# Key sums with row output and turned rows, and B, C and delta products in groups of the array

## The chip, the cores and the metric

One core of one Trainium2 chip runs the whole kernel. The metric is the device time of one execution in microseconds. The kernel before takes 1864.04 us (median of three runs, 1863.55 to 1865.31).

## What is computed

Four sequences of 512 tokens, 512 wide, go through four residual steps, each on the layer norm of the running x:

1. a selective scan (SSM) whose gate comes from x and whose input is a context of 256 columns,
2. a two-layer feed-forward net with ternary weights and inputs rounded to 8 bits, 2048 hidden units,
3. cross attention with 16 heads of 128, in which queries and keys are normed by their root mean square,
4. a mixture of eight experts, two for each token, and a shared expert.

The change touches two places. In the scan:

```
x_dbl  = x_proj_w @ u                      # u: 512 channels x 512 steps; 16 + 16 + 16 rows
dt_lo, Bm, Cm = x_dbl[:16], x_dbl[16:32], x_dbl[32:]
delta  = softplus(dt_proj_w @ dt_lo + dt_proj_b)
state  = state * exp(delta * A) + (delta * u) * B_t;   y_t = sum over n of state * C_t
```

and the norm of the keys, `k * rsqrt(mean(k*k over 128) + eps) * gk`: for every head and token the sum of 128 squares. The kernel folds the factor into the scale of the exponential of the scores.

## The kernel before, in words

The program is written by hand, one instruction stream per engine, ordered by semaphores. Time runs in four parts. First the scan of sequence 0, together with the setup of the ternary weights and 16 of the 32 units of keys (a unit is one pair of heads of one sequence). Then four turns, one for each sequence: a turn has a feed-forward stretch and eight attention groups of two heads each, and under the attention groups of turn b VectorE runs the scan of sequence b + 1. The fourth turn has no scan to feed. At the end come the experts.

**Products of the scan.** `scan_b` on TensorE (L2011) forms B, C and the low-rank input of delta together: for each half j of the 512 steps, four products of 128 x 48 weights (`xpT`) with 128 x 256 columns of u, accumulated in one PSUM bank. ScalarE copies the two halves to `xbc`, 48 rows (L962). SyncE stores 32 of them to DRAM and loads them again, broadcast over all partitions (`bc_store`, L582). `scan_c` (L2021) forms delta: for each of four blocks of channels one product of 16 x 128 weights (`dtT`) with the 16 rows of 512 columns. Its results go through a ring of two banks (`ps`), so the third waits until the first has been taken out, by VectorE for sequence 0 (L1621) and by ScalarE otherwise (L976).

**Key sums.** For a unit, `k_turned` (L2069) makes two products (heads h = 0, 1), keys in columns, each to one of the two banks `pp`. ScalarE squares each (L1066, into `k_sq`) and copies it with the gain (L1071). `k_sums` (L2085) then takes, for each head and each of four blocks of 128 tokens, the block of squares as weights and a single column of ones as moving data, so that the sums come out with tokens on partitions; ScalarE scales four columns a head into `ssv_k` (L1079). Pool raises them to the power -1/2 for many units at once (`key_rms`, L833).

**Order around the change.** The feed-forward stretch of a turn is, on TensorE (L2151 on): the gate's transposes, the input product and convolution of the next scan, the transposes of the rounded input (`in_quant`), first layer `ffn1(k)` for token blocks k = 0..3, turning of the rounded hidden block (`ffn2_turned`), second layer `ffn2(k)`. A first-layer block makes four banks of 512 columns in a ring of two (`px`). VectorE takes each bank out (`hidden_out`, L1669, instruction at L1675), ScalarE applies the gelu (L1161), VectorE finds the largest value (`hidden_scale`, L1680), rounds (`hidden_round`, L1687), TensorE turns the rounded block (L2176), ScalarE copies it as bf16 (`hq_out`, L1156), and `ffn2(k)` follows; VectorE takes its bank out (`ffn_out`, L1694). VectorE's order is hidden_out(0), hidden_out(1), hidden_scale(0), hidden_round(0), hidden_out(2), hidden_scale(1), hidden_round(1), ffn_out(0), hidden_scale(2), hidden_out(3), hidden_round(2), and so on. `ffn1(1)` is followed on TensorE by `scan_b` and both heads of one unit's key sums, then comes the turning of hidden block 0. Of the four delta products one stands before ffn2(0), one between its halves and two behind it. In the fourth turn units 0 to 3 of its eight come one after the other ahead of `in_quant`, and the sums of units 4, 5 and 6 follow ffn1(1), ffn2(0) and ffn2_with_turned(1). The last unit of a turn ("late") is summed just before the normalized rows are turned (`xn_turned`, L2273). Pool's queue in the turn is: the power for the input layer norm (`rstd`, L823), `key_rms` for the turn's units, `rstd` for the layer norm before attention, then the groups.

## Time and profile before

| what | value |
|---|---|
| median of three runs | 1864.04 us (1863.55 to 1865.31) |
| profiled execution, its span | 1866.0 us; no other time of it is shown |
| TensorE busy | 1779.9 us, 95% |
| VectorE busy | 1206.6 us, 65% |
| ScalarE busy | 1086.9 us, 58% |
| Pool busy | 258.6 us, 14% |

PE is TensorE's matmul side, PEld its weight loads, DVE VectorE, ACT ScalarE, POOL GpSimd, SP SyncE; L1980 is the line of the helper that issues nearly all products, so groups are told apart by their tiles. Busy times are sums over stages that have different limits. A granted clock (PEclk) of 1.00 is 2.4 GHz and 0.5 is 1.2 GHz; values between are means over a stretch that holds both.

### The profile page before, as it was taken

The page shows a single profiled execution, that of the slowest core. Times are in us where ns is not written, and L with a number is a line of the kernel's source. Part 1 is how long each engine was busy: PE and PEld are TensorE (multiplying, and loading weights), DVE is VectorE, ACT ScalarE, POOL GpSimd, SP SyncE. Part 2 cuts the span into 40 slices and gives each one's busy share as a digit, 9 for nine tenths or more (in the row PEclk, how much of TensorE's full clock was granted, in tenths as well). Part 3 has the DMA queues.
Part 4 walks back from the last instruction along what each step waited for, and adds up shares of the span by engine and source line. Part 5 has one row for each costly group of instructions (what it writes and reads, how often), then busy time and mean ns, then how long its engine had stood idle before and what let it go on. Part 6 is the DMA issues. An engine that isn't in the chain of part 4 may idle for free.

```text
span 1866.0 us, 26239 instructions
## 1 busy us (share of the span) xinstructions
PE 1779.9 (95%) x8434; PEld 1139.2 (61%) x8434; DVE 1206.6 (65%) x1549; ACT 1086.9 (58%) x2450; POOL 258.6 (14%) x250
## 2 busy tenths in 40 slices
PE   8899999999999999999999999998899999988998
PEld 4455545767765476767645676775457767644553
DVE  6999778977785798777678977776442010114542
ACT  5767458766754785666657765664445545445450
POOL 0002011100100020000101100010031101105570
PEclk9999999999999999999999999999899999998999
DMA  7355312333221232323122233323134342401535
GB/s 228 100 170 160 111 42 68 96 86 100 79 84 63 63 97 85 84 80 106 57 86 69 80 90 83 91 79 119 46 130 85 70 87 67 85 26 68 153 122 178
DMA packets 112891, 176.03 MB, mean 94 GB/s; under 512 B 11936, under 2 KB 64416, under 8 KB 112304
## 3 DMA queue, kind: packets, MB, share of 16 engines
q1 hardware_dynamic: 97776, 157.20, 27.9%
q0 software_dynamic: 14224, 16.28, 4.2%
q10 hardware_dynamic: 816, 1.57, 0.3%
q8 instruction: 45, 0.74, 0.2%
q14 instruction: 30, 0.25, 0.0%
HBM read 146.29 MB, written 35.02 MB: 97 GB/s over the span
## 4 chain that ended last, share of the span: by engine, by line
PE 80%; DVE 9%; ACT 6%; issue 3%; POOL 1%; ACTq 0%; DVEq 0%; POOLq 0%
PE ps L1980 28%; PE pp L1980 18%; PE px L1980 17%; PE pd L1980 6%; PE po L1980 5%; DVE arena L1516 3%; DVE arena L1508 2%; PE pp L2336 1%; ACT hbuf L1277 1%; PE pd L2307 1%; PE po L2307 1%; DVE arena L1527 1%; DVE fsc L1680 1%; PE ps L2176 1%; POOL xg_dram L903 0%
## 5 line engine op out<-in xcount | busy, mean ns | idle before, releaser
L1516 DVE TENSOR_TENSOR_SCAN arena<-arena 128x512 f32<-128x512 f32 x256 | 292.3, 1204 | 0.7
L1277 ACT ACTIVATE hbuf<-ps,shift,rms_k 128x512 f32<-128x512 f32 x256 | 198.5, 777 | 123.3 <-PE ps L1980 115.7
L1980 PE MATMUL ps<-qkT_rows 128*128 128x512 f32 x512 | 250.7, 601 | 6.7 <-ACT hbuf L1277 2.8
L1980 PE MATMUL pp<-wq,xnT 128*128 128x256 f32 x1024 | 231.2, 379 | 2.9 <-issue 2.9
L1980 PEld LDWEIGHTS pp<-wq,xnT 128*128 128x128 f32 x1024 | 189.9, 190 | 26.9 <-ACT xnT L1232 3.6
L831 POOL TENSOR_TENSOR rms<-ssv,minus_half 128x4 f32<-128x4 f32 x64 | 79.6, 1244 | 860.3 <-ACT ssv L1253 860.3
L1016 ACT ACTIVATE arena<-arena,a_neg 128x512 f32<-128x512 f32 x256 | 163.7, 722 | 0.0
L1980 PEld LDWEIGHTS po<-v_ext,hbuf 128*128 128x128 f32 x768 | 105.9, 191 | 61.2 <-issue 61.2
L1980 PEld LDWEIGHTS ps<-qkT_rows 128*128 128x128 f32 x512 | 82.2, 190 | 83.6 <-ACT hbuf L1277 58.2
L1508 DVE TENSOR_TENSOR arena<-arena,bc 128x2048 f32<-128x2048 f32 x56 | 126.3, 2287 | 6.7 <-issue 5.6
L1735 DVE TENSOR_TENSOR xc<-xc,px 128x512 f32<-128x512 f32 x64 | 43.4, 677 | 134.2 <-PE px L1980 134.2
L1980 PE MATMUL px<-wo,oT 128*128 128x512 f32 x256 | 121.8, 596 | 6.0 <-issue 6.0
L1527 DVE TENSOR_TENSOR arena<-arena,bc 128x2048 f32<-128x2048 f32 x52 | 118.7, 2282 | 0.0
L1271 ACT ACTIVATE qkT_rows<-pp 128x512 f32<-128x512 f32 x64 | 37.9, 597 | 137.4 <-PE pp L2336 137.4
L1980 PE MATMUL ps<-wo,oT 128*128 128x512 f32 x256 | 115.7, 592 | 0.0
L1980 PE MATMUL ps<-wv,ctx_att 128*128 128x256 f32 x512 | 115.7, 379 | 0.0
L1534 DVE TENSOR_TENSOR arena<-arena 128x2048 f32<-128x2048 f32 x48 | 110.0, 2292 | 5.2 <-ACT arena L1008 1.8
L1980 PE MATMUL pd<-v_ext,hbuf 128*128 128x129 f32 x768 | 106.7, 275 | 0.0
L1980 PE MATMUL po<-v_ext,hbuf 128*128 128x129 f32 x768 | 106.5, 275 | 0.0
L1980 PEld LDWEIGHTS ps<-wv,ctx_att 128*128 128x128 f32 x512 | 97.3, 190 | 13.2
L1980 PE MATMUL px<-v_ext,hbuf 128*128 128x129 f32 x512 | 99.0, 275 | 0.0
L1980 PE MATMUL pp<-ctx_att,wk 128*128 128x512 f32 x200 | 96.5, 625 | 1.0 <-issue 0.7
(341 smaller groups left out, 3027.0 us busy)
## 6 DMA issues: line engine op xcount, KB each, us to landing
bc<-bc_dram SPq DMA_DIRECT2D x56, 512.0 KB, 5.5
wo<-in_Wo SPq DMA_DIRECT2D x32, 512.0 KB, 3.6
wq<-in_Wq SPq DMA_DIRECT2D x32, 512.0 KB, 3.6
qkT_rows<-kt_dram SPq DMA_DIRECT2D x32, 512.0 KB, 4.5
hbuf<-in_w SPq DMA_DIRECT2D x8, 1024.0 KB, 9.4
wv<-in_Wv SPq DMA_DIRECT2D x32, 256.0 KB, 2.9
wk<-in_Wk SPq DMA_DIRECT2D x25, 256.0 KB, 3.0
kt_dram<-xnT SPq DMA_DIRECT2D x12, 512.0 KB, 3.3
```

Of the source, the lines that this page charges most:

```text
L831: nc.gpsimd.tensor_tensor(rms[:, j], ssv[:, j], half, ALU.pow).then_inc(rms_done, 1)
L1016: nc.scalar.activation(dA[i][:, e], delta[:, e], ACT.Exp, scale=a_neg[:, e, bass.ds(g * GH + i, 1)]).then_inc(exp_done[i], 1)
L1271: nc.scalar.activation(qT[:, h], pp[bank][:], ACT.Copy).then_inc(pp_drained[bank], 1)
L1277: nc.scalar.activation(pT[:, h, k], ps[s_use % 2][:], ACT.Exp, bias=shift[:, 0:1], scale=rms_k[:, bass.ds(G * (GH * NT) + (h * NT + k), 1) ...
L1508: V.tensor_tensor(hb[i], du, bc_i[:, 0:1, :].broadcast_to((P, EC, L)), ALU.mult).then_inc(dbu_done[i], 1)
L1516: V.tensor_tensor_scan(hb[i][:, e], dA[i][:, e], hb[i][:, e], 0.0, ALU.mult, ALU.add).then_inc(scan_done[i], 1)
L1527: V.tensor_tensor(dst, hb[i], bc_i[:, 1:2, :].broadcast_to((P, EC, L)), ALU.mult).then_inc(hc_done[i], 1)
L1534: V.tensor_tensor(u, u, hb[i], ALU.add).then_inc(y_added, 1)
L1680: V.tensor_reduce(fsc[:, 1, 0, k:k + 1], hbuf[:, k % 2], AX.X, ALU.max, apply_absolute_value=True).then_inc(hq_step, 1)
L1735: V.tensor_tensor(xc[:, k], xc[:, k], px[bank][:], ALU.add).then_inc(px_drained[bank], 1)
L1980: return nc.tensor.matmul(out, lhsT, rhs, start=first, stop=last, **kw)
L2307: m = nc.tensor.transpose(o_bank[h][:, k * P:(k + 1) * P], o_rows[:, h, k], ident[:])
```

## The change

- **Key sums.** The unit's first step (h = 0) makes four products with 32 columns of ones as weights and 256 columns of squares as moving data, one for each group of 32 columns of the array; sums come out as rows, in one bank of 256 columns. ScalarE copies that bank to `k_rows`. The second step (h = 1) turns the rows with two transposes, and ScalarE scales eight picked columns into `ssv_k`. The first step waits for the squares of both heads, the second for the copy. The two steps are moved apart in both engines' orders.
- **B, C, low-rank input.** `xpT` gets 64 columns (low rank, B, low rank again, C). The two halves of the steps go to two groups of 64 columns, alternating, and to rows 0 to 63 and 64 to 127 of `xbc`. The store of B and C is four transfers instead of one.
- **Delta.** `dtT` is loaded four times, at rows 0, 32, 64 and 96. Each of the four blocks is two products of 256 columns; the four blocks use four groups of 32 rows and four banks (two of them `po` and `pd`). Between the two rounds TensorE waits for its own semaphore. All eight products stand together, ahead of ffn2(0).
- Constants come with 18 counts of their semaphore in place of 15.

```diff
+XW = 2 * (DR + DS)
+RG = 32
...
-        xbc = dA[1][0:DR + 2 * DS, 0]
-        dlo, bcs = xbc[0:DR], xbc[DR:DR + 2 * DS]
+        xbc = dA[1][:, 0, 0:LH]
...
+        def delta_at(turn_, e):
+
+            bank, full, drained, n = at(turn_, ("C", 0), e)
+            return bank if e < 2 else (po, pd)[e - 2][:], full, drained, n
...
+                for r in range(P // RG):
+                    sp.dma_start(dtT[r * RG:r * RG + DR, :], dram["dtT"]).then_inc(const_in, 16)
...
-                sp.dma_start(bc_dram, bcs[:]).then_inc(bc_stored, 16)
-                sp.wait_ge(bc_stored, 16 * s + 16)
+                for j in range(2):
+                    for w in range(2):
+                        at_ = j * XW + w * RG + DR
+                        sp.dma_start(bc_dram[w * DS:(w + 1) * DS, j * LH:(j + 1) * LH], xbc[at_:at_ + DS, :]).then_inc(bc_stored, 16)
+                sp.wait_ge(bc_stored, 64 * s + 64)
...
-                nc.scalar.activation(ssv_k[:, bass.ds(G * (GH * NT) + h * NT, NT)], pp[bank][:, 0:NT], ACT.Identity, bias=eps[:, 0:1],
-                                     scale=1.0 / D).then_inc(pp_drained[bank], 1)
+                if h == 0:
+                    nc.scalar.activation(k_rows[:], pp[bank][:, 0:2 * P], ACT.Copy).then_inc(pp_drained[bank], 1)
+                else:
+                    src = pp[bank][:, 0:2 * P].rearrange("p (t x w) -> p x t w", t=2, w=P // 4)[:, :, :, 0]
+                    nc.scalar.activation(ssv_k[:, bass.ds(G * (GH * NT), GH * NT)].rearrange("p (x t) -> p x t", t=2), src, ACT.Identity,
+                                         bias=eps[:, 0:1], scale=1.0 / D).then_inc(pp_drained[bank], 1)
...
                 gelu(0)
                 if not scan:
                     kt_out(4)
+                kss_out(1 if scan else 4, 0)
                 gelu(1)
                 if scan:
                     scan_b(b + 1, turn_)
-                for h in range(GH):
-                    kss_out(1 if scan else 4, h)
+                kss_out(1 if scan else 4, 1)
...
                 if not scan:
                     kss_out(6, 0)
-                    kss_out(6, 1)
                 if scan:
                     softplus_abs(turn_)
                 hq_out(3)
+                if not scan:
+                    kss_out(6, 1)
...
-                for j in range(2):
-                    bank, full = use(turn_, ("B", 0), j)
-                    for e in range(EC):
-                        m = mm(bank[0:DR + 2 * DS, 0:LH], xpT[:, e], u[:, e, j * LH:(j + 1) * LH], e == 0, e == EC - 1)
-                    m.then_inc(full, 1)
+                banks = [use(turn_, ("B", 0), j) for j in range(2)]
+                for e in range(EC):
+                    for j, (bank, full) in enumerate(banks):
+                        m = mm(bank[j * XW:(j + 1) * XW, 0:LH], xpT[:, e], u[:, e, j * LH:(j + 1) * LH], e == 0, e == EC - 1,
+                               tile_position=(0, j * XW))
...
+                for turn_of_halves in range(2):
+                    for e, (bank, full) in enumerate(banks):
+                        j = (e // 2 + turn_of_halves) % 2
+                        row = j * XW + e % 2 * RG
+                        m = mm(bank[:, j * LH:(j + 1) * LH], dtT[row:row + DR, e * P:(e + 1) * P], xbc[row:row + DR, :], True, True,
+                               tile_position=(row, 0), skip_group_check=True)
+                        if turn_of_halves:
+                            m.then_inc(full, 1)
+                    if turn_of_halves == 0:
+                        m.then_inc(delta_half, 1)
+                        pe.wait_ge(delta_half, s + 1)
...
-                pe.wait_ge(k_squares, n * GH + h + 1)
-                for k in range(NT):
-                    m = mm(pp[bank][:, k:k + 1], k_sq[:, h, k * P:(k + 1) * P], ones[:, 0:1], True, True)
-                m.then_inc(pp_full[bank], 1)
+                if h == 0:
+                    pe.wait_ge(k_squares, n * GH + GH)
+                    for x in range(4):
+                        rows = slice(x * (P // 4), (x + 1) * (P // 4))
+                        m = mm(pp[bank][rows, 0:2 * P], ones[:, 0:P // 4], k_sq[:, x // 2, (x % 2) * 2 * P:(x % 2 + 1) * 2 * P], True, True,
+                               tile_position=(0, x * (P // 4)))
+                    m.then_inc(pp_full[bank], 1)
+                else:
+                    bank_of_rows, drained = k_at(n, groups, "SS", 0)
+                    pe.wait_ge(pp_drained[bank_of_rows], drained + 1)
+                    for t in range(2):
+                        m = nc.tensor.transpose(pp[bank][:, t * P:(t + 1) * P], k_rows[:, t * P:(t + 1) * P], ident[:])
+                    m.then_inc(pp_full[bank], 1)
...
-                ffn1(1)
+                ffn1(1, range(0, 2))
+                kss(1 if scan else 4, 0)
+                ffn1(1, range(2, HG))
                 if scan:
                     scan_b(b + 1, turn_)
-                for h in range(GH):
-                    kss(1 if scan else 4, h)
+                kss(1 if scan else 4, 1)
                 ffn1_with_turned(2, 0)
...
                 if scan:
-                    scan_c(b + 1, turn_, range(0, 1))
+                    scan_c(b + 1, turn_)
                 ffn2(0, 0, 2)
-                if scan:
-                    scan_c(b + 1, turn_, range(1, 2))
+                if not scan:
+                    kss(5, 0)
                 ffn2(0, 2, 4)
                 if not scan:
-                    kss(5, 0)
                     kss(5, 1)
-                if scan:
-                    scan_c(b + 1, turn_, range(2, EC))
                 ffn1_with_turned(3, 1)
...
                 ffn2_with_turned(1)
                 if not scan:
                     kss(6, 0)
+                ffn2_with_turned(2)
+                if not scan:
                     kss(6, 1)
-                ffn2_with_turned(2)
                 ffn2(3, 0, 4)
...
-                        for h in range(GH):
-                            kss(late_unit(scan), h)
-                        xn_turned()
+                        kss(late_unit(scan), 0)
+                        xn_turned(range(0, 2))
+                        kss(late_unit(scan), 1)
+                        xn_turned(range(2, NT))
```

## Rows read from the trace of the kernel before

**Rows 1.** The page's busy time of each engine, share of the span, instructions.

```profile
PE 1779.9 (95%) x8434; PEld 1139.2 (61%) x8434; DVE 1206.6 (65%) x1549; ACT 1086.9 (58%) x2450; POOL 258.6 (14%) x250
```

**Rows 2.** Windows: stretch in us, its length, busy time of each engine, granted clock.

```profile
core 0: us, PE busy (x) PEld busy (x) DVE busy (x) ACT busy (x) POOL busy (x), PEclk, DMA share, GB/s
100.00:150.00 50.00, 46.36 (x243) 27.53 (x244) 49.26 (x39) 35.80 (x66) 0.00 (x0) 1.00 0.64 191
220.00:232.00 12.00, 9.76 (x37) 5.99 (x36) 8.59 (x20) 1.46 (x3) 1.50 (x2) 0.86 0.27 96
272.00:278.00 6.00, 5.61 (x30) 2.74 (x30) 3.93 (x8) 3.16 (x5) 0.00 (x0) 0.72 0.01 3
981.00:988.00 7.00, 6.60 (x33) 2.83 (x32) 4.89 (x9) 3.63 (x6) 0.00 (x0) 0.76 0.00 0
```

**Rows 3.** Chain of waits, turns 0 and 1: start us, us, what held it.

```profile
254.41 3.58 PE ps L1980 x16
257.99 1.88 PE pp L1980 x16
...
264.24 1.05 PE ps L1980 x2
...
565.40 0.44 PE po L2307 x4
...
585.58 0.79 PE pp L1980 x8
```

**Rows 4.** Timeline of PE, ACT and DVE, feed-forward stretches of turns 0 and 1.

```profile
start us, us, engine line op out<-in xcount [idle before <-releaser]
259.73 0.61 PE L2176 MATMUL ps<-ident_bf,qkT_rows 128*128 128x128 bf16 x8
...
257.11 0.36 ACT L969 ACTIVATE arena<-ps 48x256 f32<-48x256 f32 x1
...
253.58 1.62 DVE L1675 SCALAR_TENSOR_TENSOR hbuf<-px,fsc,ws 128x512 f32<-128x512 f32 x2 [0.27 <-PE px L1980]
...
258.06 1.29 DVE L1687 TENSOR_SCALAR qkT_rows<-hbuf,fsc 128x2048 f32<-128x2048 f32 x1
...
270.04 0.75 DVE L1694 SCALAR_TENSOR_TENSOR oT<-px,fsc,ws 128x512 f32<-128x512 f32 x1 [0.87 <-PE px L1980]
...
277.82 1.61 DVE L1675 SCALAR_TENSOR_TENSOR hbuf<-px,fsc,ws 128x512 f32<-128x512 f32 x2 [0.56 <-PE px L1980]
...
613.65 1.29 DVE L1687 TENSOR_SCALAR qkT_rows<-hbuf,fsc 128x2048 f32<-128x2048 f32 x1
...
631.94 1.61 DVE L1675 SCALAR_TENSOR_TENSOR hbuf<-px,fsc,ws 128x512 f32<-128x512 f32 x2 [0.55 <-PE px L1980]
```

**Rows 5.** Groups of PE by form: xrecords | busy us, mean ns | idle before.

```profile
L1980 PE MATMUL pp<-ones,dsum 128*128 128x1 f32 x368 | 45.3, 246 | 1.0 <-ACT qkT_rows L1071 0.5 <-ACT wo L1071 0.5
L1980 PE MATMUL ps<-arena,dtT 16*128 16x512 f32 x32 | 17.3, 647 | 1.2 <-DVE arena L1621 0.7 <-issue 0.5
L1980 PE MATMUL ps<-arena,xpT 128*48 128x256 f32 x64 | 14.6, 381 | 1.7 <-ACT arena L954 1.7
```

**Rows 6.** Timeline of SP and DVE in the first 33 us.

```profile
5.39 0.56 SPq L578 DMA_DIRECT2D dtT<-in_dtT  x1
...
28.42 1.41 DVE L1621 TENSOR_SCALAR arena<-ps,dt_b 128x512 f32<-128x512 f32 x2 [0.16 <-DVE v_ext L1476]
...
31.99 0.75 DVE L1621 TENSOR_SCALAR arena<-ps,dt_b 128x512 f32<-128x512 f32 x1 [0.85 <-PE ps L1980]
```

**Rows 7.** Chain of waits, last turn.

```profile
1291.04 0.60 ACT qk_rows L1066
...
1292.51 2.75 PE pp L1980 x12
...
1378.98 3.88 PE ps L1980 x32
```

**Rows 8.** Timeline of ACT and POOL, end of the last feed-forward stretch.

```profile
1366.78 2.58 ACT L1156 ACTIVATE qk_rows<-ps,minus_bits 128x512 bf16<-128x512 int16 x4 [1.71 <-PE ps L2176]
...
1365.22 9.26 POOL L840 TENSOR_TENSOR rms_k<-ssv_k,minus_half 128x56 f32<-128x56 f32 x1 [10.86 <-ACT ssv_k L1079]
1376.17 1.01 POOL L825 TENSOR_TENSOR ln_r<-ln_ve,minus_half 128x4 f32<-128x4 f32 x1 [1.70 <-DVE ln_ve L1545]
```

More of the change, by code:

```diff
@@ L45 @@
 SAFE = 80.0
+XW = 2 * (DR + DS)
+RG = 32
+assert DR == DS == RG // 2 and 2 * XW == P
 NB = 40
@@ L569, in _ @@
                      (xpT, dram["xpT"].rearrange("(e p) k -> p e k", p=P)),
[L570 removed]
+                     (earlier, dram["earlier"]), (rt, dram["rt"]),
                      (gateT, dram["gateT"].rearrange("(c p) e -> p c e", p=P)),
@@ L968, in scan_b @@
                     act.wait_ge(full, n)
-                    nc.scalar.activation(xbc[:, i * LH:(i + 1) * LH], bank[0:DR + 2 * DS, 0:LH], ACT.Copy).then_inc(drained, 1)
+                    rows = slice(i * XW, (i + 1) * XW)
+                    nc.scalar.activation(xbc[rows, :], bank[rows, 0:LH], ACT.Copy).then_inc(drained, 1)
             def scan_c(s, turn_):
                 for e in range(EC):
-                    bank, full, drained, n = at(turn_, ("C", 0), e)
+                    bank, full, drained, n = delta_at(turn_, e)
                     act.wait_ge(full, n)
@@ L1296, in group @@
                     if is_first(g):
-                        for h in range(GH):
-                            kss_out(late_unit(scan), h)
-                        xn_out()
+                        kss_out(late_unit(scan), 0)
+                        xn_out(range(0, 2))
+                        kss_out(late_unit(scan), 1)
+                        xn_out(range(2, NT))
                         if scan:
@@ L1618, in _ @@
             for e in range(EC):
-                bank, full, drained, n = at(before_turns, ("C", 0), e)
+                bank, full, drained, n = delta_at(before_turns, e)
                 dve.wait_ge(full, n)
@@ L2014, in scan_b, with scan_c @@
                 pe.wait_ge(silu_out, 2 * s + 2)
-                for j in range(2):
-                    bank, full = use(turn_, ("B", 0), j)
-                    for e in range(EC):
-                        m = mm(bank[0:DR + 2 * DS, 0:LH], xpT[:, e], u[:, e, j * LH:(j + 1) * LH], e == 0, e == EC - 1)
-                    m.then_inc(full, 1)
-            def scan_c(s, turn_, es=range(EC)):
-                if 0 in es:
-                    wait_drained(pe, turn_, ("B", 0), range(2))
-                for e in es:
-                    bank, full = use(turn_, ("C", 0), e)
-                    mm(bank, dtT[:, e * P:(e + 1) * P], dlo[:], True, True).then_inc(full, 1)
+                banks = [use(turn_, ("B", 0), j) for j in range(2)]
[3 more added lines that the diff above has]
+                               tile_position=(0, j * XW))
+                        if e == EC - 1:
+                            m.then_inc(full, 1)
+            def scan_c(s, turn_):
+                wait_drained(pe, turn_, ("B", 0), range(2))
+                banks = [use(turn_, ("C", 0), 0), use(turn_, ("C", 0), 1)]
+                banks += [delta_at(turn_, e)[0:2] for e in range(2, EC)]
+                for turn_of_halves in range(2):
[5 more added lines that the diff above has]
+                        if turn_of_halves:
+                            m.then_inc(full, 1)
+                    if turn_of_halves == 0:
+                        m.then_inc(delta_half, 1)
+                        pe.wait_ge(delta_half, s + 1)
             def scan_end(s, turn_):
@@ L2088, in k_sums @@
                 pe.wait_ge(pp_drained[bank], at_)
-                pe.wait_ge(k_squares, n * GH + h + 1)
-                for k in range(NT):
-                    m = mm(pp[bank][:, k:k + 1], k_sq[:, h, k * P:(k + 1) * P], ones[:, 0:1], True, True)
-                m.then_inc(pp_full[bank], 1)
+                if h == 0:
[11 more added lines that the diff above has]
+                    m.then_inc(pp_full[bank], 1)
             pe.wait_ge(const_set, 1)
@@ L2271, in turn, with xn_turned @@
                     kt(late_unit(scan), h)
-                def xn_turned():
-                    for k in range(NT):
+                def xn_turned(ks):
+                    for k in ks:
                         pe.wait_ge(apn, NT * b + k + 1)
@@ L2367, in group @@
                     if is_first(g):
-                        for h in range(GH):
-                            kss(late_unit(scan), h)
-                        xn_turned()
+                        kss(late_unit(scan), 0)
+                        xn_turned(range(0, 2))
+                        kss(late_unit(scan), 1)
+                        xn_turned(range(2, NT))
                         wait_drained(pe, turn_, ("AP", 0), range(2, 4))
@@ L2619 @@
         "ipT": lay(i["L0_xattn_in_proj_w"].T), "conv_w": lay(i["L0_xattn_conv_w"]), "conv_b": lay(i["L0_xattn_conv_b"]),
-        "xpT": lay(i["L0_xattn_x_proj_w"].T), "dtT": lay(i["L0_xattn_dt_proj_w"].T), "dt_b": lay(i["L0_xattn_dt_proj_b"]),
+        "xpT": lay(np.concatenate([i["L0_xattn_x_proj_w"][a:a + DS] for a in (0, DR, 0, DR + DS)]).T), "dtT": lay(i["L0_xattn_dt_proj_w"].T), "dt_b": lay(i["L0_xattn_dt_proj_b"]),
         "A_log": lay(i["L0_xattn_A_log"]), "D": lay(i["L0_xattn_D"]),
```

22 lines of the change are left out of this document (12 added, 10 removed).

## Prediction

> **What bounds it now.** I read the page's busy shares first, then windows by stage, then the chain of waits in the stretches that the change touches, then those stretches on the timeline. TensorE is busy for 95% of the span [rows 1], which invites the sum "PE time removed is time won". The windows speak against it stage by stage. In the first scan (from about 40 to 212 us) VectorE is busy for 49.26 of 50 us [rows 2]: 16 of the 32 units of key sums lie there, and PE time saved there is worth nothing until that stage's end. The attention groups, which hold most of the rest, have no instruction that the change touches. What is left is the feed-forward stretch of each turn. There the chain runs through PE (the B/C product, then the key sums, then the turned rows) [rows 3], but only just: VectorE's rounding of hidden block 0 ends at 258.06 + 1.29 = 259.35, and PE starts to turn that block at 259.73 [rows 4]. PE is last by 0.38 us. Whatever more it saves ahead of that point becomes a wait for VectorE. From there VectorE is tight as well: it waits 0.87 us for the first down product at 270.04, and then scales, takes in block 3 and rounds [rows 4].
>
> **Prices.** An f32 product is two records: 64 for 4 scans of 8 B/C products, 32 for 4 x 4 delta products [rows 5]. A record of 256 columns takes 3.58 / 16 = 0.224 us; a delta product alone between others takes 1.05, which is 0.15 over four times that, so I charge 0.15 for a change of shape and back [rows 3]. Old key sums take 0.79 us a head, 1.58 a unit; four f32 transposes 0.44, so the two new ones 0.22 [rows 3].
> No row shows tiles side by side. Bounds for the four column groups (8 records): one after another 8 x 0.224 = 1.79 us; all groups together 2 x 0.224 = 0.45. I take the middle. Every row shows PE starting records in program order, and a group's second record needs the same part of the array as its first. So only the second record of one group can run beside the first of the next: five slots, 1.12 us. With the change of shape the row part of the key sums, X, is 1.3 us (0.6 to 1.95), or 1.2 where a wait covers the entry. The delta products are two such rounds with a wait on their own semaphore between them, which I put at 0.15 + 0.15: 2 x 1.12 + 0.3 + 0.15 = 2.7 us (1.35 to 4.0). The B/C product becomes about 2.2 us.
> The trace's program order agrees with the Trainium skill, "TensorE: Matmul & The Clock Gate", Part 3, The mechanism: matmuls start and end strictly in program order. By that section's measured packing alone (four tiles in little more than the time of one) X would be the low bound and the sum that of rival 1 below; with two records per product the order rule speaks against it, and no row before the change shows a packed product.
>
> **The sum, part by part.**
> A. Start. VectorE's four bias adds run from 28.42 to 32.74 with waits for PE, since the third product needs a drained bank; at 1.41 for two they take 2.8 once four banks are there: -1.5 [rows 6]. Three more constant loads at 0.56 each on SP's queue [rows 6] put the weight stage behind them back by 1.65 us; between nothing and that, I take +0.3, since ScalarE reads it only after its silu. A = -1.2.
> B. The end of the first scan. 16 units cost nothing while VectorE covers them (0.2 to 0.6 us each if it did not). In the last 20 us PE leads, with three head sums: 2 x 1.3 + 0.22 - 3 x 0.79 = +0.4.
> C. Turns 0 to 2. The row part of unit 1 now stands inside the first-layer product of block 1, after its second bank. VectorE takes those banks in as they come, with 0.27 us of idle time before them [rows 4], so block 1 and its rounding end X later; of that 0.38 was slack: +0.92. The savings of the B/C product (3.58 - 2.2) and of the key sums before that point (1.88 [rows 3]) go into PE's wait, which becomes about 2.5 us. Then all four delta products stand before the first down product, for which VectorE waits; before, two did (2 x 1.05): 2.7 - 2.1 = +0.6. The last two (1.92 before) were already covered. C = 3 x 1.5 = +4.6.
> The further queues: the four stores of B and C (SP) have some 40 us until their first use, and ScalarE's copy of the rows (256 columns, 0.36 [rows 4]) falls between two gelus. At nothing, or up to 0.4 a turn if a gelu has to wait. The late key sums of these turns wait for a second square, but save as much: 0.
> D. Clock. In turn 0 the granted clock fell to 0.72 at 272 to 278, in turn 2 to 0.76 [rows 2]: between rounding block 0 and the end of taking in block 3, turn 0 took 21.37 us and turn 1 19.9 [rows 4], so 1.5 us was lost, twice. VectorE's work now covers that place: -3.0. But the new idle time of 2.5 us can lower the clock elsewhere. The nearest row is the idle time of 1.89 us at 221 us, with 0.86 over 12 us, 1.7 us of clock [rows 2]. Zero to 1.7 a turn; I take 0.8. D = -0.6.
> E. Turns 1 and 2 begin with a head's product and at once its key sums. These now need the second head's square: 0.65 (0.60 and the release) + 1.2 - 0.79 = +1.08; the second part saves 0.79 - 0.22 = 0.57. E = 2 x 0.5 = +1.0. Behind the wait on PE stands the next scan's input product.
> F. Last turn. From the second square to the next unit's product it took 1292.51 - 1291.04 = 1.47 us [rows 7]. Now: square 0.60, release 0.03, rows 1.2, copy 0.38, release 0.14 = 2.35, so +0.88 less 0.57, three times: +0.9. The fourth unit +0.5. Unit 4's rows stand inside block 1's product (+1.3; before, the sums lay in a wait for VectorE), unit 5's inside the first down product (+1.3), unit 6's balance out. But unit 6's second part moves behind ScalarE's last rounding copies, which end at 1369.36 [rows 8]. Pool's power over 56 columns, 9.26 us long, starts only then instead of at 1365.22, and in Pool's queue it stands ahead of the layer norm's power, which began at 1376.17 [rows 8]. It would end near 1379.1: 2.9 us late. Of that 0.7 is covered by the shorter key sums before the normalized rows are turned (1378.98 [rows 7]): +2.2. F = +6.2.
> Sum: -1.2 + 0.4 + 4.6 - 0.6 + 1.0 + 6.2 = **+10.4 us**, on a profiled span of 1866.0 us, 2.0 us (0.1%) over the median of the runs; moved to that median: 1864.0 + 10.4 = **1874.5 us**. A measurement of this kernel can tell about 0.2%, 3.7 us.
>
> **Rivals.**
> 1. *All four groups stream together* (X = 0.6, or 0.5 where a wait covers the entry; deltas 1.35): faster. A -1.2; B 1.2 + 0.22 - 2.4 = -1.0; C 0.22 - 0.75, three times, -1.6 (within VectorE's 0.87 of idle time); D -0.6; E -0.4; F 6.2 falls to 1.5, since each of its row parts shrinks but Pool's delay stays; the late sums of turns 0 to 2 give -1.9. Together -5.2: 1859 us. Between X = 1.3 (+10.4) and 0.6 (-5.2) the sign turns near 0.83 us. For it: nothing ties different column groups together. Against: the two records per product. The Trainium skill, "TensorEngine Tiling (Array Packing)", Key Properties, has different tiles load and multiply in parallel, which is this rival; no run so far shows it.
> 2. *No overlap* (X = 1.95, deltas 4.0): A -1.2, B +1.7, C 3 x 3.5 = +10.4, D -0.6, E +2.4, F +11, late sums +2.0: +25.7, 1890 us. For it: no row shows two tiles at once. Against: the groups write different partitions.
> 3. *PE time is the bound after all* [rows 1]: then the saved PE time counts, at pairwise overlap 4 x 1.35 for B/C and 4 x 1.35 for the deltas, the key sums being about even: -11, 1853 us. Against it: rows 2 and 4. It would also hold if the author's moves had slack that I miss.
>
> **Chances.** Forecast 0.47, rival 1 0.28, rival 2 0.12, rival 3 0.10, the rest 0.03. Faster by over 0.2%: most of rivals 1 and 3, 0.30; within 0.2%: the edge of rival 1 and a mild forecast, 0.12; slower: 0.58. The range goes from the lower side of rival 1 to just short of rival 2: 1856 to 1888; the forecast case alone, with its clock term and copies, has 1869 to 1880.
>
> **What would show it.** Right: PE idle for 2 us and more before turning block 0 in turns 0 to 2, with VectorE's rounding there about X later against the block before; the row part taking about 1.1 us from its first to its last record; first-scan end about a microsecond earlier; in the last turn Pool's power of 56 columns ending after the layer norm's variance is ready, and the first normalized row late by it. Wrong: if the four row products show starts a few tens of ns apart and 0.5 us in all, rival 1; if the rounding of block 0 is no later than before, my step C fails; if Pool's order has no wait behind it, that part of F fails.

## The result, and the profile after

The changed kernel takes 1867.65 us (median of 14 executions, 1864.16 to 1869.06), the kernel before 1863.54 (14 executions): a ratio of 1.0016, 95% interval 1.0009 to 1.0023, so about 3 us slower by the ratio (the medians lie 4.1 us apart) where 10.4 were forecast. The profiled execution (span 1862.5, its own time 1864.16) is the fastest of the 14: mean granted clock 0.986, median of the 14 is 0.984. It is shorter than the profiled execution of the kernel before (span 1866.0), so it shows where things happen, and stretches are compared only with their clocks beside them; what the clock takes in a usual execution has to be read from the clocks of all of them.

The page's busy line of the changed kernel, to set beside [rows 1]:

```profile
PE 1732.8 (93%) x8242; PEld 1088.4 (58%) x8274; DVE 1206.3 (65%) x1549; ACT 1089.8 (59%) x2450; POOL 257.7 (14%) x250
```

TensorE has 47 us less to do and nothing is won. The timeline of PE in the feed-forward stretch of turn 0 says why (columns: start, us, operation, idle time before it and what ended it); it answers to [rows 3, 4]:

```profile
249.64 0.64 PE L2001 MATMUL pp<-qk_rows,ones 128*32 128x256 f32 x8
250.21 1.90 PE L2001 MATMUL px<-w1t,v_ext 128*128 128x512 bf16 x8
252.04 1.95 PE L2001 MATMUL ps<-arena,xpT 128*64 128x256 f32 x16
253.92 0.44 PE L2133 MATMUL pp<-ident,k_rows 128*128 128x128 f32 x2
257.11 0.62 PE L2218 MATMUL ps<-ident_bf,qkT_rows 128*128 128x128 bf16 x8 [2.75 <-DVE qkT_rows L1708]
...
261.56 0.48 PE L2001 MATMUL ps<-arena,dtT 16*128 16x256 f32 x2
...
263.00 3.63 PE L2001 MATMUL px<-w2t,qk_rows 128*128 128x512 bf16 x15
...
271.91 2.80 PE L2001 MATMUL px<-w1t,v_ext 128*128 128x512 bf16 x8 [2.49 <-DVE hbuf L1696]
274.51 2.70 PE L2001 MATMUL px<-w2t,qk_rows 128*128 128x512 bf16 x8
```

Four readings. The row part takes 250.21 - 249.64 = 0.57 us, not 1.3. All eight delta products take 263.00 - 261.56 = 1.44, not 2.7; the B/C product 253.92 - 252.04 = 1.88. What is saved becomes two waits for VectorE, 2.75 and 2.49 us. Behind the second, eight records of 512 columns take 2.80 and 2.70 us instead of 1.90: a part of them runs at half the clock. The kernel before has no wait for VectorE at this place, only one of 0.39 us for ScalarE, and yet a slow product behind it:

```profile
271.92 0.38 PE L2176 MATMUL ps<-ident_bf,qkT_rows 128*128 128x128 bf16 x4
272.69 0.61 PE L2176 MATMUL ps<-ident_bf,qkT_rows 128*128 128x128 bf16 x4 [0.39 <-ACT arena L976]
273.09 3.38 PE L1980 MATMUL px<-w1t,v_ext 128*128 128x512 bf16 x8
```

The windows of the changed kernel, by stretches that each end at the start of a layer-norm power on Pool (turns 1 and 2; the last turn in two parts), and a short one around that second wait:

```profile
core 0: us, PE busy (x) PEld busy (x) DVE busy (x) ACT busy (x) POOL busy (x), PEclk, DMA share, GB/s
271.00:277.00 6.00, 5.09 (x16) 1.98 (x17) 4.11 (x5) 1.41 (x1) 2.23 (x2) 0.72 0.00 0
...
579.53:645.74 66.21, 58.65 (x294) 27.04 (x297) 49.80 (x84) 41.46 (x53) 3.99 (x3) 1.00 0.15 46
933.03:1001.61 68.58, 61.30 (x294) 28.24 (x297) 49.82 (x84) 41.59 (x53) 3.99 (x3) 0.95 0.15 44
1288.90:1372.06 83.16, 66.32 (x329) 29.90 (x332) 43.48 (x75) 41.21 (x67) 10.35 (x4) 0.98 0.14 53
1372.06:1398.98 26.92, 21.54 (x101) 17.17 (x102) 10.08 (x30) 13.23 (x40) 6.68 (x8) 0.94 0.52 179
```

0.72 is a mixture of the two levels, and it is the 0.72 that the kernel before had at this place [rows 2]: the dip did not go away. Turns 1 and 2 run the same instructions; one takes 66.21 us at a clock of 1.00 and the other 68.58 at 0.95. In the kernel before the same two stretches take 66.73 (1.00) and 68.24 (0.97):

```profile
583.54:650.27 66.73, 64.33 (x301) 30.09 (x299) 49.82 (x84) 41.77 (x53) 3.99 (x3) 1.00 0.15 46
937.66:1005.90 68.24, 65.86 (x301) 30.55 (x299) 49.90 (x84) 41.80 (x53) 3.99 (x3) 0.97 0.14 44
```

At the full clock a turn is thus 0.5 us shorter than before.

Two more places, VectorE in the first scan (to [rows 6]) and the end of the last feed-forward stretch (to [rows 8]):

```profile
28.44 1.41 DVE L1642 TENSOR_SCALAR arena<-ps,dt_b 128x512 f32<-128x512 f32 x2 [0.16 <-DVE v_ext L1497]
29.77 0.74 DVE L1642 TENSOR_SCALAR arena<-po,dt_b 128x512 f32<-128x512 f32 x1
30.43 0.74 DVE L1642 TENSOR_SCALAR arena<-pd,dt_b 128x512 f32<-128x512 f32 x1
...
76.75 2.29 DVE L1529 TENSOR_TENSOR arena<-arena,xnT 128x2048 f32<-128x2048 f32 x1 [1.48 <-PE pd L2001]
...
1362.84 9.26 POOL L854 TENSOR_TENSOR rms_k<-ssv_k,minus_half 128x56 f32<-128x56 f32 x1 [14.65 <-ACT ssv_k L1098]
...
1368.72 0.17 DVE L1566 TENSOR_SCALAR ln_ve<-ln_mv 128x4 f32<-128x4 f32 x1
...
1372.06 1.01 POOL L839 TENSOR_TENSOR ln_r<-ln_ve,minus_half 128x4 f32<-128x4 f32 x1
...
1373.90 2.38 PE L2001 MATMUL ps<-ident,hbuf 128*128 128x128 f32 x15 [3.02 <-DVE hbuf L1581]
```

The bias adds follow each other without waits, 1.6 us won, and at 76.75 VectorE gives 1.48 of it back waiting for TensorE's sum of y. At the end the variance is ready at 1368.89 and its power starts at 1372.06, 3.2 us later, behind the power over 56 columns; TensorE stands 3.02 us.

### The profile page after: what moved, and what is told of

Read it like the earlier page. It is cut to its first block, busy times and chain, and to the rows that moved or that the text cites. A ratio compares the mean times of both kernels' runs of the same rounds, so it can differ in the third digit from the quotient of the medians.

```text
span 1862.5 us, 25914 instructions
## 1 busy us (share of the span) xinstructions
PE 1732.8 (93%) x8242; PEld 1088.4 (58%) x8274; DVE 1206.3 (65%) x1549; ACT 1089.8 (59%) x2450; POOL 257.7 (14%) x250
## 4 chain that ended last, share of the span: by engine, by line
PE 78%; DVE 11%; ACT 6%; issue 3%; POOL 1%; DMA 0%; ACTq 0%; DVEq 0%; SPq 0%; POOLq 0%
PE ps L2001 27%; PE px L2001 18%; PE pp L2001 17%; PE pd L2001 6%; PE po L2001 5%; DVE arena L1537 2%; PE pp L2377 1%; DVE arena L1529 1%; ACT hbuf L1297 1%; DVE fsc L1701 1%; PE po L2348 1%; PE pd L2348 1%; ACT arena L1031 1%; DVE arena L1548 1%; PE ps L2218 1%
## 5 line engine op out<-in xcount | busy, mean ns | idle before, releaser
L2001 PE MATMUL pp<-wq,xnT 128*128 128x256 f32 x1024 | 231.3, 380 | 2.9 <-issue 2.9
L2001 PEld LDWEIGHTS pd<-v_ext,hbuf 128*128 128x128 f32 x768 | 96.0, 192 | 0.0
```

Of the source, the lines that this page charges most:

```text
L2001: return nc.tensor.matmul(out, lhsT, rhs, start=first, stop=last, **kw)
```

## The experiments

Theory P says that the places of the new work cost what the streaming wins; theory C that the clock does. Times are medians; "to before" is the ratio to the kernel before on the same chip, with its 95% interval. The clock is the median over all executions; the kernel before has 0.986 (35 executions).

**One half of the change at a time.** The key sums and their places without the scan's products, and the reverse.

> The kernel before with the key sums of the change and their new places alone; the products for B, C, low-rank input and delta stay as before. Theory C (clock): the four row products do stream together (0.57 us up to the next PE work), but the PE time they free becomes idle time, and stretches at the half clock follow it; the changed kernel's profiled execution, its fastest, had a granted clock of 0.986 and the other executions 0.981 to 0.986. Theory P (places): what the streaming wins at the full clock is given back by the row part inside the first-layer product of block 1 (+0.57 a turn) and by Pool's power over 56 columns, which delays the last turn by about 3 us. P: end of the first scan -1.0, turns -0.5 each, last turn +1.5: within 1.5 us of the kernel before, with its granted clock. C: 2 us or more over the kernel before, at a granted clock lower by 0.001 to 0.002.

> The kernel before with the products for B, C, low-rank input and delta of the change alone; the key sums stay as before. Theory P (places): VectorE's four bias adds without waits give -1.6 at the start, and the delta products ahead of the first down product take 1.44 us in place of 2.1, -0.6 in each of three turns; no new place costs anything: 3 to 3.5 us under the kernel before. Theory C (clock): the product for B and C, 1.95 us in place of 3.58, leaves TensorE idle for about 1.2 us ahead of turning hidden block 0 in each of three turns and for several us early in the first scan; half-clock stretches take the gain: within 1.5 us of the kernel before, at a lower granted clock.

The key sums alone: 1867.71 us, to before 1.0017 (1.0006 to 1.0028), at a clock of 0.9865. They lose 3.7 us with no loss of clock, where P said 1.5 at most and C a lower clock. That leaves their places, the first scan's among them, at more than P reckoned; this run does not divide the loss among them. The products alone: 1865.73, 1.0005 (0.9996 to 1.0014), clock 0.981. That is C's outcome: the median clock is five thousandths lower, and the gain that P forecast is not there. PE's timeline of that kernel, turn 0:

```profile
255.93 0.62 PE L2202 MATMUL ps<-ident_bf,qkT_rows 128*128 128x128 bf16 x8 [1.24 <-DVE qkT_rows L1701]
...
270.74 2.63 PE L1994 MATMUL px<-w1t,v_ext 128*128 128x512 bf16 x8 [2.49 <-DVE hbuf L1689]
273.16 2.88 PE L1994 MATMUL px<-w2t,qk_rows 128*128 128x512 bf16 x8
```

The wait of 2.49 us, and half the clock behind it, come with the scan's products alone. In this run too all eight delta products stand ahead of the first down product, so their shorter time and their new place are not told apart.

**Two places moved.**

```diff
# pool_early: ScalarE, then TensorE
-                hq_out(3)
                 if not scan:
                     kss_out(6, 1)
+                hq_out(3)
...
-                ffn2_with_turned(2)
+                ffn2(2, 0, 2)
                 if not scan:
                     kss(6, 1)
+                ffn2_turned(3, range(0, 2))
+                ffn2(2, 2, 3)
+                ffn2_turned(3, range(2, 4))
+                ffn2(2, 3, 4)
# rows_after: TensorE
-                ffn1(1, range(0, 2))
-                kss(1 if scan else 4, 0)
-                ffn1(1, range(2, HG))
+                ffn1(1)
+                kss(1 if scan else 4, 0)
```

> The changed kernel with one move: the second part of unit 6's key sums in the last turn stands between the halves of the second-layer product of block 2, and ScalarE scales it ahead of its last rounding copies, so that Pool's power over 56 columns starts some 4 us earlier. Theory P (places): the layer norm's power no longer waits for it and the last turn is 2.5 to 3 us shorter: 2.5 to 3 us under the changed kernel, about level with the kernel before. Theory C (clock): the same move frees TensorE's 3 us of idle time there, and the half-clock stretch behind it as well, 1 us more; the rest of the changed kernel's loss, 0 to 1 us over the kernel before, stays.

> The changed kernel with one move: in all four turns the row part of one unit's key sums stands behind the whole first-layer product of block 1 (and ahead of the product for B and C), not inside it. Theory P (places): VectorE's rounding of hidden block 0 is 0.57 us earlier against the block before in all four turns: 2.3 us under the changed kernel. Theory C (clock): TensorE's wait ahead of turning block 0 falls from about 2.7 to 1.6 us in turns 0 to 2, so a part of the half-clock stretches goes too: 2.3 us or more under the changed kernel, with a granted clock higher by up to 0.001. If neither the wait nor the clock matters here, the same time as the changed kernel within 1 us.

> The changed kernel with the two moves of the earlier runs together: unit 6's second part ahead of ScalarE's last rounding copies in the last turn, and in all four turns the row part of one unit behind the first-layer product of block 1. By the marks of the layer-norm powers on Pool, at equal half-clock time, the first move is worth 3.3 us in the last turn and the second 1.2 us there and about 0.5 us in each other turn. Theory P (places): their sum, 6 us under the changed kernel, 2 to 3 us under the kernel before. Theory C (clock): the two moves also take idle time from TensorE; the two runs had 7.2 and 4.5 us, so up to 11 us under the changed kernel, 7 to 8 under the kernel before.

pool_early: 1860.49, 0.9980 (0.9970 to 0.9990); rows_after: 1863.20, 0.9994 (0.9982 to 1.0006); both: 1856.47, 0.9963 (0.9950 to 0.9977). They take 7.2, 4.5 and 11.2 us off the changed kernel by the medians, and 6.7, 4.1 and 9.9 by the ratios, either way more than P's 3, 2.3 and 6. For the first, the timeline at the end of the last feed-forward stretch:

```profile
1362.30 9.26 POOL L854 TENSOR_TENSOR rms_k<-ssv_k,minus_half 128x56 f32<-128x56 f32 x1 [11.81 <-ACT ssv_k L1098]
...
1371.25 0.17 DVE L1566 TENSOR_SCALAR ln_ve<-ln_mv 128x4 f32<-128x4 f32 x1
1371.52 1.01 POOL L839 TENSOR_TENSOR ln_r<-ln_ve,minus_half 128x4 f32<-128x4 f32 x1
...
1373.36 2.05 PE L2001 MATMUL ps<-ident,hbuf 128*128 128x128 f32 x16
```

The power over 56 columns now ends as the variance is ready (1371.42), the layer norm's starts 0.1 us later, and TensorE turns the first rows 1.84 us after that start, as in the changed kernel (1373.90 - 1372.06): the 3 us are gone. What the moves won beyond P's numbers is not told apart by these runs; the median clock accounts for little of it (0.985, 0.984 and 0.986). One lead is in the profiles: the stage of the experts, which no move touches, took 463.5 us in the changed kernel's, 459.6 in pool_early's, 462.6 in rows_after's and 460.4 in that of both moves, the two short ones at a clock of 1.00 for 0.99. One profile each does not tell whether that belongs to the moves or to the execution.

**TensorE's waits filled.** Products whose result nobody reads go to a bank that is drained; they change nothing but that TensorE works there.

```diff
+                def fill(i, count):
+                    bank, at_ = k_at(unit_at(b, i)[0], b * NG, "SS", 0)
+                    pe.wait_ge(pp_drained[bank], at_ + 1)
+                    for _ in range(count):
+                        mm(pp[bank][:], xqT[:, 0, 0:P], w1t[:, 0, 0:512], True, True)
...
                 kss(1 if scan else 4, 1)
+                fill(1 if scan else 4, 5 if scan else 14)
...
                 ffn2_turned(1, range(2, 4))
+                fill(1 if scan else 5, 9)
                 ffn1(3, range(2, 4))
```

> The kernel before with the products for B, C, low-rank input and delta of the change alone, and 3 products of no use ahead of turning hidden block 0, 9 ahead of the second half of the first-layer product of block 3, in turns 0 to 2. Without them this kernel had a median granted clock of 0.981 where the kernel before had 0.986, and 20 us at the half clock in its turns 0 to 2 where the kernel before had 7. Theory C (clock): 3 to 5 us under the same kernel without them, 1.5 to 3.5 us under the kernel before, at a clock of 0.985 or more. Theory P (places): no more than 1 us off the kernel without them.

> The kernel with both moves, and with products of no use (bf16, 512 columns, into a drained bank) where TensorE waits for VectorE in the feed-forward stretch: 5 ahead of turning hidden block 0 in turns 0 to 2 and 14 in the last turn, 9 ahead of the second half of the first-layer product of block 3 in each turn. They add 8 to 23 times 0.22 us of TensorE work a turn, all of it meant to lie in its waits. Theory C (clock): the half-clock stretches behind those waits go, each worth 1.1 to 1.5 us in the stretches between the layer-norm marks, two a turn: 4 us or more under the kernel with both moves, at a granted clock higher by 0.003 or more. Theory P (places): the clock is not what the changed kernel lost, so no gain: from the same time to 2 us over, where a filled wait was shorter than its products.

> The changed kernel with the same products of no use, and 5 ahead of turning hidden block 0 in turns 0 to 2 as well. Theory C (clock), strong: 6 to 8 us under the changed kernel, and under the kernel before that is filled by 1 to 4 us, since the streaming of the groups then shows and only Pool's delay (3.3 us), the row part inside block 1 and the first scan's wait stand against it. Weak: 6 us under the changed kernel, but still 3 to 4 us over the filled kernel before. Theory P (places): the same as the changed kernel within 2 us.

> The changed kernel with products of no use in turns 0 to 2 alone, 5 ahead of turning hidden block 0 and 9 ahead of the second half of the first-layer product of block 3. Filling all four turns took 10.1 us off the changed kernel. If the change itself brought half-clock time into turns 0 to 2, by making TensorE wait there, this run is 5 to 8 us under the changed kernel (the rest, 2 to 4, being the last turn's, which the kernel before has as well). If most of the loss lies in the last turn, it is less than 3 us under the changed kernel.

> The kernel before, unchanged but for products of no use in TensorE's waits: 9 ahead of the second half of the first-layer product of block 3 in each turn, 14 ahead of turning hidden block 0 in the last turn (before, turns 0 to 2 have no wait there). This is the control for the filled runs: how much of what filling gives was lost in the kernel before already. Its profiled execution had 7 us at the half clock in turns 0 to 2 and 14 in the last feed-forward stretch, at 1.0 to 1.5 us for each 3.4. Theory C (clock) in its strong form (the change brought the half-clock time): 3 us or less under the kernel before. In its weak form (both kernels lose about as much there): 4 to 7 us under it, so that the filled pair differs as the unfilled one does. Theory P (places): no gain, up to 2 us over.

> The kernel before with products of no use in the last turn alone: 14 ahead of turning hidden block 0, 9 ahead of the second half of the first-layer product of block 3. In the run that filled all four turns of the kernel before, its turns 0 to 2 had no waits to fill there and lost 5 us and more, while its last turn, where it has such waits, was 3.15 us shorter (105.82 for 108.97 us between the layer-norm marks). If the half-clock time of the last turn is a loss that both kernels have, this run is about 3 us under the kernel before. If the last turn's gain there hung on something else, it is level with the kernel before within 1 us.

| kernel | us | to before | clock | without filling |
|---|---|---|---|---|
| products alone (scan_filled) | 1860.05 | 0.9985 (0.9976 to 0.9995) | 0.986 | 1865.73, 0.981 |
| both moves (both_filled) | 1850.42 | 0.9930 (0.9916 to 0.9943) | 0.991 | 1856.47, 0.986 |
| changed (after_filled) | 1857.52 | 0.9971 (0.9960 to 0.9982) | 0.9895 | 1867.65, 0.984 |
| changed, turns 0 to 2 alone (after_turns) | 1860.74 | 0.9979 (0.9970 to 0.9988) | 0.987 | 1867.65, 0.984 |
| before (before_filled) | 1874.55 | 1.0066 (1.0051 to 1.0080) | 0.9845 | 1864.29, 0.986 |
| before, last turn alone (before_last) | 1863.35 | 0.9993 (0.9983 to 1.0002) | 0.989 | 1864.76, 0.986 |

In the two last rows the last column is the kernel before as it was timed beside that run. Work that computes nothing makes the changed kernel 10 us faster (8.4 by the ratios; C had 6 to 8), 6.9 of it in turns 0 to 2. Filling saves nothing by itself: at a clock of 1.00 a filled turn 1 takes 66.22 us (after_turns, below) and the unfilled one 66.21. The kernel before shows the other side: there the same place has no wait, PE's timeline of before_filled runs through, and the nine products are added work. That run misses every forecast: C had it up to 7 us under the kernel before, P at most 2 over, and it is 10.3 over.

```profile
274.54 0.61 PE L2176 MATMUL ps<-ident_bf,qkT_rows 128*128 128x128 bf16 x8
274.98 2.10 PE L1980 MATMUL pp<-w1t,v_ext 128*128 128x512 bf16 x9
276.93 1.89 PE L1980 MATMUL px<-w1t,v_ext 128*128 128x512 bf16 x8
```

```profile
585.15:655.31 70.16, 67.54 (x305) 31.72 (x308) 49.90 (x84) 41.80 (x53) 4.00 (x3) 0.98 0.14 44
```

But the products are not the whole of its loss. Turn 1 (the line above, a window) takes 70.16 us for 66.73, 3.4 more for about 2.1 us of products, at a clock of 0.98 for 1.00; the half clock there stands ahead of the nine products, in the first half of the product of block 3. Turn 0, with the same instructions, is as long as before (65.68 for 65.65). So the waits of turns 0 to 2 are new with the change, but dips at this place are not: they come and go between turns of one execution in the kernel before as well, and what else than a wait brings them is open.

The waits of the last turn are in both kernels, but filling them in the kernel before gave 1.4 us, with an interval that includes no gain, not the 3 expected. In that profile the half clock fell on the first-layer product ahead of the filling (6.19 us for 16 records) and on a part of the fourteen products themselves (4.49 us). Turn 0 in the changed kernel with its turns 0 to 2 filled:

```profile
269.31 2.11 PE L2001 MATMUL pp<-w1t,v_ext 128*128 128x512 bf16 x9
271.96 1.89 PE L2001 MATMUL px<-w1t,v_ext 128*128 128x512 bf16 x8 [0.55 <-DVE hbuf L1696]
273.93 1.89 PE L2001 MATMUL px<-w2t,qk_rows 128*128 128x512 bf16 x8
```

And its windows for turns 1 and 2, then those of both_filled for turns 1 and 2 and the last turn's two parts:

```profile
578.65:644.87 66.22, 61.95 (x313) 28.30 (x311) 49.81 (x84) 41.47 (x53) 4.00 (x4) 1.00 0.15 46
932.16:998.39 66.23, 61.94 (x313) 28.31 (x311) 49.83 (x84) 41.47 (x53) 3.99 (x3) 1.00 0.15 45
```

```profile
580.62:646.33 65.71, 61.62 (x308) 28.22 (x311) 49.81 (x84) 41.49 (x53) 4.00 (x3) 1.00 0.14 46
933.63:999.33 65.70, 61.64 (x308) 28.19 (x311) 49.81 (x84) 41.49 (x53) 4.00 (x3) 1.00 0.17 46
1286.63:1364.09 77.46, 68.77 (x343) 31.10 (x347) 43.48 (x75) 39.56 (x64) 10.35 (x4) 1.00 0.14 54
1364.09:1389.38 25.29, 20.96 (x111) 15.71 (x110) 10.09 (x30) 14.80 (x43) 6.68 (x7) 1.00 0.58 198
```

With the clock at 1.00 in these stretches the prices of the places can be read clean. A turn: 66.73 before, 66.22 changed, 65.71 with the row part behind block 1; so that place costs 0.5. The last turn, both parts: 79.73 + 26.09 = 105.8 in the filled kernel before, 81.49 + 26.71 = 108.2 in the filled changed one (where a clock of 0.94 is left in the second part, behind Pool's delay), 77.46 + 25.29 = 102.75 with both moves. The windows of the last turn in before_filled and after_filled:

```profile
1303.26:1382.99 79.73, 72.90 (x384) 41.02 (x388) 43.48 (x75) 38.72 (x64) 10.38 (x3) 1.00 0.14 53
1382.99:1409.08 26.09, 22.07 (x117) 17.32 (x116) 10.10 (x30) 14.68 (x43) 6.68 (x7) 1.00 0.55 192
```

```profile
1286.06:1367.55 81.49, 69.72 (x351) 31.53 (x355) 43.50 (x75) 41.22 (x67) 10.35 (x4) 1.00 0.14 54
1367.55:1394.26 26.71, 21.33 (x101) 16.97 (x102) 10.09 (x30) 13.22 (x40) 6.68 (x8) 0.94 0.52 180
```

**Do the column groups work side by side?**

```diff
-                        rows = slice(x * (P // 4), (x + 1) * (P // 4))
-                        m = mm(pp[bank][rows, 0:2 * P], ones[:, 0:P // 4], k_sq[:, x // 2, (x % 2) * 2 * P:(x % 2 + 1) * 2 * P], True, True,
-                               tile_position=(0, x * (P // 4)))
+                        m = mm(pp[bank][:, 0:2 * P], ones[:, 0:P], k_sq[:, x // 2, (x % 2) * 2 * P:(x % 2 + 1) * 2 * P], True, True)
```

> The changed kernel with the four row products of a unit on the whole array, one after the other (128 columns of ones in place of 32), all four in the same rows of the bank, so that only the last quarter's sums are left: this leaves out three quarters of the key sums. If the column groups work side by side in the changed kernel, the row part now takes 8 records of 0.224 us, 1.8 us, in place of 0.57. If they took turns there, it takes the same time as before. With 1.2 us more in each row part, theory P (places) has the changed kernel's time plus 1.2 us for two parts at the end of the first scan, three inside block 1, two at the starts of turns 1 and 2, four cycles and two more units of the last turn and three late units: 14 to 18 us over the changed kernel. Theory C (clock): TensorE idles less, so some half-clock time goes: 8 to 13 us over it.

This kernel leaves out three quarters of the key sums. 1886.66 us, 1.0126 (1.0111 to 1.0142): 19 us over the changed kernel (20.5 by the ratios). The timeline of its turn 0:

```profile
254.47 1.89 PE L2001 MATMUL pp<-qk_rows,ones 128*128 128x256 f32 x8
256.20 1.89 PE L2001 MATMUL px<-w1t,v_ext 128*128 128x512 bf16 x8
```

1.73 us against 0.57: the four groups do run together. The Trainium skill, "TensorE: Matmul & The Clock Gate", Measured speedup vs the span model, has 3.07 times for four tiles along the rows of the array; here, with four groups of columns, it is 1.73 / 0.57 = 3.0. And 1.16 us more in each of 32 row parts cost 19 us (P's sum was 14 to 18). In the two profiles the first part of the last turn grows by 9.5 us, about eight units times 1.16, and turns 0 to 2 by 1.9, 3.4 and 2.6: there the key sums' places are on the path, as the prediction's parts C, E and F have it. The first scan, with 16 of the 32, ends 4.8 us later, little more than what its end varies by between profiles (below).

**The first scan.** `columns` is set for its 16 units.

```diff
+                if columns:
+                    pe.wait_ge(k_squares, n * GH + h + 1)
+                    for k in range(NT):
+                        m = mm(pp[bank][:, k:k + 1], k_sq[:, h, k * P:(k + 1) * P], ones[:, 0:1], True, True)
```

> The changed kernel with the old key sums (a column of ones as moving data) for the 16 units of the first scan, the new ones everywhere else. In the changed kernel VectorE waits 1.48 us for TensorE's sum of y at 75.3 to 76.75 us, where the kernel before has no wait: TensorE stands 0.38, 0.58 and 0.78 us for squares and for the copy of the rows ahead of it. If that is where the 1.6 us that VectorE gains at the start went, this wait goes, and the time is 0.5 to 1.5 us under the changed kernel (1.5 won, up to 1.0 lost again at the end of the first scan, where the new sums are shorter). If the wait has another cause, it stays and the time is up to 1 us over the changed kernel.

> Both moves, the products of no use, and the old key sums in the first scan, with the change's products for B, C and delta and its key sums in the turns. Against the kernel with both moves and the filled waits: 1 to 3 us less if the first scan's wait goes (0.65 to 2.75 us of it in the profiled executions of the changed key sums); the same or 1 us more if it stays. Against the kernel before: 13 to 16 us less.

In the changed kernel TensorE waits at the new sums, for squares, for the copy of the rows and for squares again:

```profile
63.10 0.64 PE L2001 MATMUL pp<-dsum,ones 128*32 128x256 f32 x8 [0.38 <-ACT dsum L1081]
64.32 0.41 PE L2133 MATMUL pp<-ident,k_rows 128*128 128x128 f32 x2 [0.58 <-ACT k_rows L1095]
...
72.38 0.64 PE L2001 MATMUL pp<-dsum,ones 128*32 128x256 f32 x8 [0.78 <-ACT dsum L1081]
```

first_columns: 1867.30, 1.0021 (1.0011 to 1.0030), no difference that can be told from the changed kernel, at a clock of 0.983. But its profile shows VectorE's instruction of 76.75 with no wait before it:

```profile
75.35 2.26 DVE L1532 TENSOR_TENSOR arena<-arena,xnT 128x2048 f32<-128x2048 f32 x1
```

all_four: 1848.32, 0.9919 (0.9906 to 0.9932), 2 us under both_filled, with intervals that overlap; it is the fastest, 16 us under the kernel before. The wait is caused by the new sums; what it is worth on the whole time is not shown. The mark that ends the first scan (the first layer-norm power) stands at 227.4 to 228.0 in the four profiles that have the change's scan products with the old sums there, at 227.6 to 231.3 in seven with the new sums, and at 228.9 to 230.7 in three with the first scan of the kernel before.

## Why the prediction was wrong, and where it was right

**Prices: the step that failed.** "So only the second record of one group can run beside the first of the next" gave X = 1.3 us; it is 0.57, and the deltas 1.44 for 2.7. Both are rival 1's values, whose mechanism is what happens. The terms built on them fall with them:

- A: -1.6 for -1.5 at the bias adds; the three more loads, forecast +0.3, put nothing behind (ScalarE's first copy of the ternary weights starts at 39.28 us, at 40.72 before). **B** took VectorE's cover for granted, but TensorE's waits for squares and for the copy of the rows (0.38, 0.58 and 0.78 us) made VectorE wait 1.48 us. How much of A's gain outlives the first scan is not told.
- C and E: forecast +1.5 a turn and +0.5 more in turns 1 and 2 (E's 0.65 + 1.2 - 0.79 is 1.06, not 1.08, which changes nothing); measured -0.5 in turn 1 at the full clock. That the rounding of block 0 comes about X later was right: from the first bank taken in to the rounding it is 8.84 us (246.92 to 255.76), 8.32 before. The moved row part costs 0.5 there, more than the X - 0.38 = 0.2 of that step, as the 0.38 of slack is gone once TensorE waits there 2.75 us; the shorter deltas win back more (VectorE's 0.87 us of idle time ahead of the first down product [rows 4] is gone).
- F: forecast +6.2, measured +2.4 with the waits filled (and 0.94 left in its second part). Of it Pool's queue, forecast 2.9 us late, is 3.2 late; the three cycles, forecast +0.9, stay as they were (from one unit's product to the next's 1295.20 - 1288.62 = 6.58 us, 1299.16 - 1292.51 = 6.65 before [rows 7]).

**D: the second step that failed, and it decides the outcome.** With about the measured prices rival 1 is at -5.2 us, and the kernel is 3 us slower. The prediction took -3.0 for dips that VectorE's work would cover, and 0.8 a turn for new idle time. The dip stayed (0.72 at the same place), now behind a wait of 2.49 us, and TensorE waits 2.75 and 2.49 us a turn; nor was its work behind that place covered by VectorE, as filling the waits won 6.9 us. Rival 1's late sums of turns 0 to 2, -1.9, came to little too: the stretch between layer-norm marks that holds the first of them takes 287.30 us for 287.39.

What a thousandth of mean clock costs is an estimate: the 12 executions of the key sums alone go from 1865.34 us at 0.988 to 1871.65 at 0.983, 1.3 us for each 0.001; the changed kernel's own two at 0.986 (1864.16 and 1866.40) and two at 0.981 (1867.64 and 1867.66) give 0.5. By these the changed kernel's 0.984 for 0.986 is 1.0 to 2.5 us, and the 0.003 that after_turns gets back 1.5 to 3.8 of its 6.9; the rest of those 6.9 stays open. So, with -0.5 for each of three turns: turns -1.5, last turn +2.4, clock +1.0 to +2.5, together +1.9 to +3.4 without the first scan, whose share is not told. Measured are +3.0 by the ratio and 4.1 by the medians. How much of the clock's part stems from the new waits, and how much from dips that the kernel before has too, the runs do not divide.

The direction was forecast rightly, in part by luck: row parts and deltas were charged too much and the clock too little, and the two errors partly cancel; Pool's queue was right.

## What to carry to other kernels

Where another engine sets the end, faster products become idle time of TensorE, and here that idle time was not free (filling it won 6.9 us): look at the granted clock behind each new wait and count it as a cost of the saving. When an instruction moves, ask which queue its consumer stands in and what stands behind that; one power on Pool cost 3 us here. A loss that a repair must lift is best found by giving each suspected place its own run at an equal clock.

## What the runs showed of the hardware that was not expected

Four products of 256 columns on four column groups take 0.57 us, f32's two records included, so the pairing of records ties nothing between these groups. Five and nine products of no use in waits of 2.75 and 2.49 us kept the granted clock at 1.00 in a place where it was 0.72, and the 16 records behind the second took 3.8 us instead of 5.5; where no such wait was, the same nine cost time, and half clock stood ahead of them in two turns of three. Executions of one kernel (the key sums alone) differ by 0.006 in mean clock and 6 us in time, more than this change moves.
